# Rotary tables as 32 rows copied on chip, a third buffer for query halves, earlier query weights, and another end, in an eight-core attention and feed-forward layer

## The chip, the cores and the metric

The kernel runs on 8 cores of one Trainium2 chip. Each core computes one sequence of the batch on its own; the cores exchange nothing. The time of a run is the device time of the slowest core, in microseconds (us). TensorE is PE in the profile, VectorE DVE, ScalarE ACT, GpSimd POOL and SyncE SP. Most DMAs are issued from SP, those that convert float32 to bfloat16 from POOL.

## What is computed

For one core, with x of 2048 tokens by 1024 channels and 16 heads of 64:

```python
xn = (x - mean) / sqrt(var + 1e-5) * gamma
q, k, v = xn @ Wq, *split(xn @ Wkv)          # 16 heads of 64
q = rotary(q) / 8;  k = rotary(k);  kt = k @ W_bilinear[head]
a = softmax(q @ kt.T) @ v @ Wo
x1 = layernorm(x + a)
p  = x1 shifted by one token (zero first)
xr = mu_r * x1 + (1 - mu_r) * p;   xk = mu_k * x1 + (1 - mu_k) * p
out = layernorm(x1 + sigmoid(xr @ Wr.T) * (relu(xk @ Wk.T)**2 @ Wv.T))
```

## The kernel before

**Three stretches.** The code has one program per engine, and each walks the same lists of jobs (START, DURING, AFTER) in the same order. START (to about 170 us) normalises x and makes keys, queries and the first half of the values. DURING (to about 850 us) is the attention: 512 units of two score matmuls, an exponential on ACT (line 819) and the value and sum matmuls, with the output projection and the feed-forward of token quarters 0 to 2 put in between. AFTER is what is left when attention ends: the last head pair's division, the output projection, and the feed-forward of quarter 3.

**START.** `ln1 n` (n = 0 to 15) handles 128 tokens: DVE takes statistics (line 846) and centres (862), POOL makes the deviation (597, 600), ACT scales into `XNB` (755), SP transposes `XNB` into `XBF` by DMA and then loads x of n + 5 (478, 468). Five iterations later stands `v n`: 8 matmuls (1172), whose result ACT casts out of its PSUM bank (772). Between these stand the first rotary items. Item `it` is 256 channels by 512 tokens of keys or queries: jobs `e it` and `o it` (8 matmuls each, line 1196; even and odd rotary components), DVE multiplies by the tables of token quarter nt (`TAB[nt]`, lines 913 and 923) into `TROT` or `TROTE`, POOL combines to the halves `EO[it % 2]` (625). For a key item `b it` follows (PE 1208, ACT cast 782); for a query item SP moves the halves to `QT` with 8 DMAs (538). Items 0 to 6, 8 are keys of the first two quads, 7 and 9 their queries, then 10 to 13 keys and 14 queries, 15 to 18 keys and 19 queries. Jobs take the 8 PSUM banks in turn (`b` takes two), so each matmul group waits until the bank of some eight groups before has been read.

**What order sets.** Every engine's queue is in order. In START, `SP` loads table 0 between turns 2 and 3, the others after turns 6, 9 and 12. POOL loads the query weights `WQ[0]`, `WQ[1]` after item 5's halves (lines 629 to 632: they lie over memory that the transposes read, so POOL first waits for all sixteen), and `WQ[2]`, `WQ[3]` and the rest of the value weights after item 9. Before it writes `EO[it % 2]`, POOL waits until item it - 2 has been used (lines 615 to 619): by `b` if it was a key item, by the 8 DMAs' landing if it was a query item.

**AFTER.** `release` copies the last sums from PSUM (1055, 1056), `invert` takes reciprocals (1060), `spread` copies them in 8 pieces of 32 partitions (1068), DVE multiplies (1094), and PE finishes the output projection (1153). Statistics and normalisation follow (981, 846, 744). `t ch` transposes 128 channels of the quarter (1237); ACT copies them to `YTB` (789), POOL subtracts the shifted from the unshifted (695), DVE makes `XK` and `XR` (1045). The first four `k` jobs run together, channel by channel, as `XK` comes (1396). Then gates (`r`: PE 1259, ACT 809) and values (`w`: PE 1271, DVE 1023, 1029) of 4 token tiles in two halves, statistics (846, 856), deviation on POOL, normalisation on ACT (744) and the store.

## Time and profile before

| | |
|---|---|
| time of three runs | 952.87 us median (950.07 to 1057.99) |
| time of the profiled execution | 949.2 us |
| its span, slowest core (core 1) | 947.7 us |
| spans of the 8 cores | 938.3 to 947.7 us |
| busy: PE, ACT, DVE, POOL | 807.5, 643.0, 545.0, 304.7 us |
| START, DURING, AFTER on core 1 | about 170, 680, 97 us |

The span is what the profiler saw of the slowest core, from the first to the last instruction; 1.5 us of the execution's time lie around it. The median of the three runs is 3.7 us above the profiled execution. All rows below are of core 1.

### The profile page before, as it was taken

The numbers are of one execution on the slowest core, as the hardware profiler recorded it, in microseconds if no ns is written. First come the engines' busy times: TensorE is split into PE (matmuls) and PEld (weight loads), VectorE is DVE, ScalarE is ACT, GpSimd is POOL, SyncE is SP. The second block draws the span as 40 slices with busy tenths as digits, with TensorE's granted clock in tenths as the row PEclk, the third lists the DMA queues.
The fourth block names the chain that finished last, engine by engine and source line by source line (L and its number), as shares of the span: only waits on it lengthen the run. The fifth ranks groups of instructions, "written<-read, shape, count | busy, mean of one in ns | idle before, by whom it ended". The sixth has DMA issues, their size and how long they took to land.

```text
span 947.7 us, 21803 instructions; the slowest of 8 cores (938.3 to 947.7 us)
## 1 busy us (share of the span) xinstructions
PE 807.5 (85%) x7168; PEld 332.0 (35%) x7168; DVE 545.0 (58%) x982; ACT 643.0 (68%) x683; POOL 304.7 (32%) x371
## 2 busy tenths in 40 slices
PE   0699769999998979879998887999989899996794
PEld 0234323333333323333343333334333434432341
DVE  3595537354666644785456476634647764467743
ACT  1444325677776898887888779788988978871212
POOL 1155345200346402447212123321213342132422
PEclk9799979999999999999999999999999999998797
DMA  9994560000033143602232651133375417628002
GB/s 213 292 297 90 101 102 15 14 2 3 24 82 67 46 102 90 135 3 46 47 59 78 161 114 41 24 67 49 87 156 118 85 23 157 106 79 168 7 1 89
DMA packets 41810, 81.47 MB, mean 86 GB/s; under 512 B 22120, under 2 KB 27368, under 8 KB 36712
## 3 DMA queue, kind: packets, MB, share of 16 engines
q0 software_dynamic: 6656, 38.80, 23.4%
q1 hardware_dynamic: 35048, 41.27, 15.3%
q8 instruction: 64, 1.05, 0.5%
q14 instruction: 42, 0.34, 0.2%
HBM read 102.07 MB, written 8.39 MB: 117 GB/s over the span
## 4 chain that ended last, share of the span: by engine, by line
PE 58%; DVE 13%; issue 11%; ACT 7%; DMA 5%; POOL 4%; SPq 2%; DVEq 0%; POOLq 0%; ACTq 0%
PE psO L1323 9%; PE psA L1301 6%; ACT PB L819 6%; PE psG L1259 5%; PE psB L1301 4%; PE psF L1271 4%; PE psL L1333 4%; DVE RSP L1068 3%; PE psG L1153 2%; PE psF L1172 2%; PE psG L1196 2%; DVE XR L1045 2%; PE psG L1248 2%; PE psF L1248 2%; PE psF L1153 2%
## 5 line engine op out<-in xcount | busy, mean ns | idle before, releaser
L819 ACT ACTIVATE PB<-psA,CVEC 128x1024 bf16<-128x1024 f32 x256 | 288.2, 1126 | 118.4 <-PE psA L1301 113.0
L819 ACT ACTIVATE PB<-psB,CVEC 128x1024 bf16<-128x1024 f32 x256 | 287.0, 1121 | 0.0
L1323 PE MATMUL psO<-PB,VT 128*32 128x512 bf16 x2048 | 139.9, 388 | 4.2 <-DVE OST L1055 3.5
L1301 PE MATMUL psB<-QT,KTT 64*128 64x512 bf16 x512 | 100.1, 384 | 32.4 <-ACT PB L819 32.0
L1301 PE MATMUL psA<-QT,KTT 64*128 64x512 bf16 x512 | 101.2, 391 | 10.6 <-ACT PB L819 8.5
L625 POOL TENSOR_TENSOR EO<-TROT,TROT 128x512 bf16<-128x512 f32 x60 | 77.0, 1305 | 89.1 <-DVE TROT L923 71.8
L717 POOL TENSOR_TENSOR QT<-OST,RSP 128x512 bf16<-128x512 f32 x31 | 40.7, 1313 | 151.1 <-DVE RSP L1068 151.1
L1068 DVE COPY RSP<-RCP 32x256 f32<-32x256 f32 x256 | 83.4, 326 | 8.2
L1333 PE MATMUL psL<-PB,ONES 128*32 128x256 bf16 x2048 | 82.2, 276 | 0.0
L597 POOL TENSOR_SCALAR RS<-MV 128x1 f32<-128x1 f32 x48 | 16.7, 348 | 181.5 <-DVE MV L856 181.2
L1333 PEld LDWEIGHTS psL<-PB,ONES 128*32 128x32 bf16 x2048 | 55.7, 98 | 32.6 <-issue 2.1
L1323 PEld LDWEIGHTS psO<-PB,VT 128*32 128x32 bf16 x2048 | 43.9, 96 | 65.3 <-issue 42.9
L1301 PEld LDWEIGHTS psA<-QT,KTT 64*128 64x128 bf16 x512 | 25.2, 93 | 104.1 <-issue 103.9
L1060 DVE RECIPROCAL RCP<-RCP 128x256 f32<-128x256 f32 x32 | 55.8, 1745 | 0.9
L695 POOL TENSOR_TENSOR TMIX<-YTB 128x512 f32<-128x512 f32 x32 | 37.6, 1186 | 47.1 <-DVE YTB L999 20.7
L1301 PEld LDWEIGHTS psB<-QT,KTT 64*128 64x128 bf16 x512 | 31.2, 93 | 59.8 <-issue 52.4
L1259 PE MATMUL psG<-WF,XR 128*128 128x512 bf16 x192 | 50.1, 381 | 0.0
L1271 PE MATMUL psF<-WF,QT 128*128 128x512 bf16 x192 | 49.8, 381 | 0.0
L1055 DVE COPY OST<-psO 128x512 f32<-128x512 f32 x32 | 22.0, 686 | 48.3 <-PE psL L1333 48.3
L1023 DVE SCALAR_TENSOR_TENSOR GV<-GATE,psF 128x512 f32<-128x512 f32 x24 | 16.5, 687 | 57.8 <-PE psF L1271 45.2
L846 DVE BATCH_NORM_STATS2 BNS<-Y 128x6 f32<-128x512 f32 x64 | 44.1, 690 | 4.6 <-DVE Y L981 3.9
L681 POOL TENSOR_TENSOR QT<-TMIX 128x512 bf16<-128x512 f32 x32 | 33.0, 1041 | 36.6 <-DVE TMIX L1014 36.6
(268 smaller groups left out, 1174.2 us busy)
## 6 DMA issues: line engine op xcount, KB each, us to landing
XTL<-xres SPq DMA_DIRECT2D x16, 512.0 KB, 7.0
XRES<-xres SPq DMA_DIRECT2D x32, 256.0 KB, 4.0
out<-Y SPq DMA_DIRECT2D x16, 512.0 KB, 2.8
WF<-wr POOLq DMA_DIRECT2D x7, 1024.0 KB, 10.0
WF<-wvf POOLq DMA_DIRECT2D x7, 1024.0 KB, 9.8
WF<-wkf POOLq DMA_DIRECT2D x6, 1024.0 KB, 11.9
WF<-wo POOLq DMA_DIRECT2D x6, 1024.0 KB, 13.0
TAB<-tab SPq DMA_DIRECT2D x4, 1024.0 KB, 7.6
```

Of the source, the lines that this page charges most:

```text
L625: g.tensor_tensor(out=EO[it % 2][x][:], in0=tr[2 * x][:], in1=tr[2 * x + 1][:], op=op).then_inc(c_po, 1)
L717: g.tensor_tensor(out=cs(QT, blk % NPR, blk // NPR), in0=OST[:], in1=RSP[:], op=ALU.mult).then_inc(f_ntt, 1)
L819: s.activation(out=PB[u % (2 * NPV)][:], in_=SBANK[u % 2][:], func=AF.Exp, scale=f32(0.125), bias=CVEC[:, blk:blk + 1]).then_inc(f_exp, 1)
L846: v.bn_stats(out=BNS[b][:, 6 * h:6 * h + 6], in_=src).then_inc(l_st, 1)
L1060: v.reciprocal(out=RCP[:], in_=RCP[:]).then_inc(f_rc, 1)
L1068: v.tensor_copy(out=RSP[r:r + 32, c0:c0 + 256], in_=RCP[32 * q:32 * q + 32, :]).then_inc(f_sp, 1)
L1153: return t.matmul(bank(job), QT[:, lo:lo + 128], wf[:, 512 * ic:512 * ic + 512], start=(ic == 0), stop=(ic == NCH - 1))
L1259: ins = t.matmul(out, XR[:, lo:lo + 128], wf[:, 512 * cc:512 * cc + 512], start=(cc == 0), stop=(cc == NCH - 1))
L1271: ins = t.matmul(out, QT[:, lo:lo + 128], wf[:, 512 * cc:512 * cc + 512], start=(cc == 0), stop=(cc == NCH - 1))
L1301: ins = t.matmul(SBANK[u % 2][:, 512 * hh:512 * hh + 512], KTT[64 * hh:64 * hh + 64, 2048 * pr + 128 * kc:2048 * pr + 128 * kc + 128], QT[ ...
L1323: t.matmul(PSO[32 * q:32 * q + 32, :], VT[:, lo:lo + 32], PB[u % (2 * NPV)][:, 512 * (q // 2):512 * (q // 2) + 512], start=(kc == 0), stop ...
L1333: ins = t.matmul(PSL[32 * q:32 * q + 32, 0:256], ONES32[:], PB[u % (2 * NPV)][:, 256 * q:256 * q + 256], start=(kc == 0), stop=(kc == NTC ...
```

## The change

1. **Tables.** Each `TAB[nt]` is loaded as 32 rows (256 KB instead of 1 MB), and ACT copies these rows to partitions 32, 64 and 96, three copies a table: after `ln1` 5, 6, 7 for table 0, after `ln1` 9, 10, 11 for table 1, 12, 13, 14 for table 2, and after `v` 12, 13, 14 for table 3. DVE waits for all three (`c_tab`).
2. **Halves.** Query items write a third buffer `EO[2]`; key items alternate between the first two by key number. Only a query item waits for the DMAs of the query item before.
3. **Query weights** 0 and 1 are loaded after item 3's halves, with the same wait for the sixteen transposes ahead.
4. **Last head pair.** No copies out of PSUM: the reciprocal and the product read PSUM, and ACT makes four of the eight spread copies.
5. **Shift of quarter 3.** ACT writes bank times 1 - mu, one token on, into `YTB`, twice per channel tile (L833 of the changed kernel); DVE adds bank times mu (L1067 there) and puts in the first column; POOL has no part. A bank is now read until DVE's second operation is over (`wait_read` of `t`).
6. **Last tiles.** ACT normalises a tile one `w` job later, and the last tile is normalised on DVE in two halves, each stored on its own.

```diff
-        tabs.reshape(4, 128, NNT, 512).transpose(2, 1, 0, 3).reshape(NNT, 128, 2048))
+        tabs.reshape(4, 32, NNT, 512).transpose(2, 1, 0, 3).reshape(NNT, 32, 2048))
...
+        def halves(it):
+
+            if it >= NIS:
+                return EO[it % 2]
+            return EO[2] if ITEMS[it][0] == "q" else EO[KEY_INDEX[it] % 2]
...
-                y.dma_start(out=TAB[nt][:], in_=tab_h[nt]).then_inc(s_tab[nt], 16)
+                y.dma_start(out=TAB[nt][0:32, :], in_=tab_h[nt]).then_inc(s_tab[nt], 16)
...
-                    if it >= 2:
-                        if ITEMS[it - 2][0] == "k":
-                            g.wait_ge(c_b, KEY_INDEX[it - 2] + 1)
-                        else:
+                    quads = [QUAD_ITEM[qd] for qd in range(NQD)]
+                    if it >= NIS:
+                        g.wait_ge(c_b, len(KEY_INDEX))
+                        if it - 2 >= NIS:
                             wait_rows(g, it - 2)
+                    elif it in quads:
+                        if it > quads[0]:
+                            wait_rows(g, quads[quads.index(it) - 1])
+                    elif KEY_INDEX[it] >= 2:
+                        g.wait_ge(c_b, KEY_INDEX[it] - 1)
...
-                    if it == 5:
+                    if it == 3:
                         for i in range(4):
                             g.wait_ge(s_xt[i], 64)
...
+            COPIES = {("ln1", 5 + 4 * nt + k): (nt, k + 1) for nt in range(2) for k in range(3)}
+            COPIES |= {("ln1", 12 + k): (2, k + 1) for k in range(3)}
+            COPIES |= {("v", 12 + k, 0): (3, k + 1) for k in range(3)}
+
             def on(job):
+                act_on(job)
+                if job in COPIES:
+                    nt, k = COPIES[job]
+                    s.wait_ge(s_tab[nt], 16)
+                    s.copy(out=TAB[nt][32 * k:32 * k + 32, :], in_=TAB[nt][0:32, :]
+                           ).then_inc(c_tab, 1)
...
+                elif kind == "t" and job[1] == NNT - 1:
+                    ch, i = job[2], INDEX[job]
+                    s.wait_ge(t_mm, i + 1)
+                    s.wait_ge(t_d, 2 * i - 2 if ch >= 2 else 2 * NCH * (NNT - 1))
+                    s.wait_ge(t_com, 2)
+                    for x in range(2):
+                        s.mul(out=shifted(ch, x)[:, 1:512], in_=bank(job)[:, 0:511],
+                              mul=COM[x][:, ch:ch + 1]).then_inc(t_bs, 1)
...
-                elif kind == "w" and job[1] == NNT - 1 and job[2] == 1 and job[3] > 0:
-                    normalise(16 + 8 * job[1] + 4 + job[3] - 1, job[3] - 1)
+                elif kind == "w" and job[1] == NNT - 1 and job[2] == 1 and job[3] > 1:
+                    normalise(16 + 8 * job[1] + 4 + job[3] - 2, job[3] - 2)
...
+                    for x in range(2):
+                        v.tensor_copy(out=shifted(ch, x)[:, 0:1],
+                                      in_=BEG[x][:, ch:ch + 1]).then_inc(t_b0, 1)
+                    v.wait_ge(t_mm, i + 1)
+                    v.wait_ge(t_bs, 2 * ch + 2)
+                    for x, (mu, dst) in enumerate(((MUKC, XK), (MURC, XR))):
+                        v.wait_ge(t_b0, 2 * ch + x + 1)
+                        v.scalar_tensor_tensor(
+                            out=dst[:, 512 * ch:512 * ch + 512], in0=bank(job),
+                            scalar=mu[:, ch:ch + 1], in1=shifted(ch, x)[:, 0:512],
+                            op0=ALU.mult, op1=ALU.add).then_inc(t_d, 1)
...
+                elif kind == "t" and job[1] == NNT - 1:
+                    t.wait_ge(t_bs, 2 * job[2] + 2)
+                    t.wait_ge(t_d, 2 * INDEX[job] + 2)
```

The order of ACT in START, from the cast of `WK` to the fourth value tile, was this (L755 scales, L772 casts values, L763 and L766 cast weights):

```order
L755 ACTIVATE XNB_72<-XTL_60,RS_169 128x1024
L772 CAST VT<-psA 128x512
L755 ACTIVATE XNB_73<-XTL_61,RS_170 128x1024
L772 CAST VT<-psA 128x512
L755 ACTIVATE XNB_74<-XTL_62,RS_171 128x1024
L763 CAST WBB_110<-WBF_77 128x512
L763 CAST WBB_111<-WBF_78 128x512
L772 CAST VT<-psB 128x512
```

In the changed kernel the same place reads (L798 scales, L787 is the table copy, L815 casts values):

```order
L798 ACTIVATE XNB_72<-XTL_60,RS_171 128x1024
L787 COPY TAB_82<-TAB_82 32x2048
L815 CAST VT<-psA 128x512
L798 ACTIVATE XNB_73<-XTL_61,RS_172 128x1024
L787 COPY TAB_82<-TAB_82 32x2048
L815 CAST VT<-psA 128x512
L798 ACTIVATE XNB_74<-XTL_62,RS_173 128x1024
L806 CAST WBB_112<-WBF_77 128x512
L806 CAST WBB_113<-WBF_78 128x512
L787 COPY TAB_82<-TAB_82 32x2048
L815 CAST VT<-psB 128x512
```

Each copy stands behind the scaling of its `ln1` job and ahead of the cast of the value tile of five iterations before.

The order of ACT at the end of the kernel was this (L809 is a gate, L744 a normalisation of one token tile):

```order
L809 ACTIVATE GATE_128<-psA 128x512
L744 ACTIVATE Y<-Y,NM_172,RS_168 128x1024
L809 ACTIVATE GATE_127<-psB 128x512
L744 ACTIVATE Y<-Y,NM_173,RS_169 128x1024
L809 ACTIVATE GATE_128<-psO 128x512
L744 ACTIVATE Y<-Y,NM_174,RS_170 128x1024
L744 ACTIVATE Y<-Y,NM_175,RS_171 128x1024
```

In the changed kernel it reads (L860 a gate, L775 a normalisation):

```order
L860 ACTIVATE GATE_130<-psA 128x512
L860 ACTIVATE GATE_129<-psB 128x512
L775 ACTIVATE Y<-Y,NM_174,RS_170 128x1024
L860 ACTIVATE GATE_130<-psO 128x512
L775 ACTIVATE Y<-Y,NM_175,RS_171 128x1024
L775 ACTIVATE Y<-Y,NM_176,RS_172 128x1024
```

The normalisations have moved one gate back, and that of the last tile has gone to DVE.

## Rows read from the trace of the kernel before

**Rows 1.** Windows: stretch, length, busy time (x instructions) of each engine; PEclk, DMA, GB/s
```profile
120.00:140.00 20.00, 11.50 (x40) 3.75 (x38) 5.59 (x9) 4.03 (x8) 10.25 (x10) 0.76 0.71 121
170.00:840.00 670.00, 607.85 (x6214) 249.76 (x6214) 380.33 (x703) 550.51 (x553) 199.54 (x230) 0.99 0.34 71
```
**Rows 2.** PE's timeline in START: start us, duration us, what, idle before and releaser
```profile
39.22 3.57 PE L1172 MATMUL psB<-WVB,XBF 128*128 128x512 bf16 x8 [2.88 <-DMA XBF<-XNB]
...
69.79 1.89 PE L1172 MATMUL psL<-WVB,XBF 128*128 128x512 bf16 x8
...
77.34 1.89 PE L1172 MATMUL psB<-WVB,XBF 128*128 128x512 bf16 x8
...
98.95 5.30 PE L1196 MATMUL psB<-XBF,WQ 128*128 128x512 bf16 x16 [4.08 <-DMA WQ<-wq]
...
125.48 1.04 PE L1208 MATMUL psB<-EO,WBB 64*128 64x512 bf16 x4 [4.57 <-POOL EO L625]
...
136.29 0.37 PE L1208 MATMUL psG<-EO,WBB 64*128 64x512 bf16 x1 [3.93 <-POOL EO L625]
```
**Rows 3.** ACT's timeline in START
```profile
50.81 1.88 ACT L766 CAST VT<-WKF 128x2048 bf16<-128x2048 f32 x1
...
68.41 0.56 ACT L772 CAST VT<-psL 128x512 bf16<-128x512 f32 x1
...
75.82 0.57 ACT L772 CAST VT<-psB 128x512 bf16<-128x512 f32 x1
```
**Rows 4.** DVE's timeline in START
```profile
45.89 1.29 DVE L913 TENSOR_TENSOR TROT<-psO,TAB 128x512 f32<-128x512 f32 x2 [2.49 <-PE psO L1196]
...
63.54 1.23 DVE L913 TENSOR_TENSOR TROT<-psF,TAB 128x512 f32<-128x512 f32 x2
```
**Rows 5.** DMA issues of START: count, KB each, median us from issue to landing
```profile
TAB<-tab SPq DMA_DIRECT2D x4, 1024.0 KB, 7.6
```
**Rows 6.** SP's timeline: issues of table 0, and of the last three transposes
```profile
30.06 0.43 SPq L472 DMA_DIRECT2D TAB<-tab  x1
...
72.34 7.59 SPq L478 DMA_TRANSPOSE XBF<-XNB  x3
```
**Rows 7.** POOL's timeline in START
```profile
92.48 1.18 POOL L632 DMA_DIRECT2D WQ<-wq  x2
...
118.39 2.49 POOL L625 TENSOR_TENSOR EO<-TROT,TROT 128x512 bf16<-128x512 f32 x2 [5.49 <-DMA QT<-EO]
...
133.66 4.93 POOL L625 TENSOR_TENSOR EO<-TROT,TROT 128x512 bf16<-128x512 f32 x4 [8.33 <-DMA QT<-EO]
```
**Rows 8.** DVE's timeline at the end of attention
```profile
853.77 0.68 DVE L1055 COPY OST<-psO 128x512 f32<-128x512 f32 x1
...
854.89 1.75 DVE L1060 RECIPROCAL RCP<-RCP 128x256 f32<-128x256 f32 x1
856.75 2.64 DVE L1068 COPY RSP<-RCP 32x256 f32<-32x256 f32 x8
```
**Rows 9.** DVE's timeline in the shift of quarter 3: first, a middle and last operation
```profile
881.34 1.43 DVE L1045 SCALAR_TENSOR_TENSOR XK<-TMIX,MUKC,YTB 128x512 bf16<-128x512 f32 x1 [1.05 <-POOL TMIX L695]
...
886.36 1.52 DVE L1045 SCALAR_TENSOR_TENSOR XR<-TMIX,MURC,YTB 128x512 bf16<-128x512 f32 x1
...
897.42 0.74 DVE L1045 SCALAR_TENSOR_TENSOR XR<-TMIX,MURC,YTB 128x512 bf16<-128x512 f32 x1
```
**Rows 10.** PE's timeline: last transposes, first job after the shift, last matmuls
```profile
882.79 0.60 PE L1237 MATMUL psL<-IDF,Y 128*128 128x128 f32 x4
...
898.51 3.62 PE L1248 MATMUL psB<-XK,WL 128*128 128x512 bf16 x16
...
932.12 1.89 PE L1271 MATMUL psL<-WL,QT 128*128 128x512 bf16 x8
```
**Rows 11.** DVE's timeline in the last tile
```profile
938.30 0.69 DVE L1023 SCALAR_TENSOR_TENSOR GV<-GATE,psL 128x512 f32<-128x512 f32 x1 [3.22 <-ACT GATE L809]
```
**Rows 12.** ACT's timeline, the last normalisation
```profile
943.41 1.24 ACT L744 ACTIVATE Y<-Y,NM,RS 128x1024 f32<-128x1024 f32 x1 [0.29 <-POOL NM L605]
```

More of the change, by code:

```diff
@@ L333, in build_nc @@
     PRV = A("PRV", [128, 8], F32, offset=212800)
+    COM = [A(f"COM{x}", [128, 8], F32, offset=208320 + 32 * x) for x in range(2)]
+    BEG = [A(f"BEG{x}", [128, 8], F32, offset=208384 + 32 * x) for x in range(2)]
     PSA = nc.alloc_psum_tensor("psA", [128, 1024], F32)
@@ L439, in build_nc, with shifted, spread_of @@
         block = st.enter_context(nc.Block())
+        def shifted(ch, x):
+            return YTB[2 * (ch % 2) + x]
+        def spread_of(copy, q):
+            hh, c0 = q // 2, 256 * (q % 2)
+            for r in (64 * hh, 64 * hh + 32):
+                yield copy(out=RSP[r:r + 32, c0:c0 + 256], in_=RCP[32 * q:32 * q + 32, :])
+        def halves(it):
+            if it >= NIS:
+                return EO[it % 2]
+            return EO[2] if ITEMS[it][0] == "q" else EO[KEY_INDEX[it] % 2]
         def wait_rows(eng, it):
@@ L520, in store @@
                 row = 512 * j + 128 * tt
+                if j == NNT - 1 and tt == 3:
+                    for h in range(2):
+                        y.wait_ge(d_last, h + 1)
+                        y.dma_start(out=out_h[row:row + 128, 512 * h:512 * h + 512],
+                                    in_=ytile(tt, h)).then_inc(s_out[tt], 16)
+                    return
                 y.wait_ge(d_ap, 8 * j + 4 + tt + 1)
@@ L684, in on @@
                         load_wf(8 * j + 6 + dm // 4)
-                elif kind == "t":
+                elif kind == "t" and job[1] < NNT - 1:
                     _, j, ch = job
@@ L833, in act_program @@
                     on(job)
+            s.wait_ge(f_rc, NBLK)
+            s.wait_ge(f_ntt, NBLK - 1)
+            for q in range(2, 4):
+                for ins in spread_of(s.copy, q):
+                    ins.then_inc(f_sp, 1)
             for job in LATE + AFTER:
@@ L1078, in dve_program @@
             v.wait_ge(s_const, 32)
+            for x, mu in enumerate((MUKC, MURC)):
+                v.tensor_scalar(out=COM[x][:], in0=mu[:], scalar1=-1.0, op0=ALU.mult,
+                                scalar2=1.0, op1=ALU.add).then_inc(t_com, 1)
+            v.wait_ge(t_com, 2)
             for u in range(0, NU, NPV):
@@ L1089, in dve_program @@
                     spread(u // NTC - 1)
-            release(NBLK - 1)
-            invert(NBLK - 1)
-            spread(NBLK - 1)
+            v.wait_ge(f_pv, NU)
+            v.wait_ge(f_ntt, NBLK - 1)
+            v.reciprocal(out=RCP[:], in_=PSL[:, 0:256]).then_inc(f_rc, 1)
+            v.wait_ge(f_rc, NBLK)
+            for q in range(2):
+                for ins in spread_of(v.tensor_copy, q):
+                    ins.then_inc(f_sp, 1)
             v.wait_ge(f_sp, 8 * NBLK)
-            v.tensor_tensor(out=cs(QT, NPR - 1, NNT - 1), in0=OST[:], in1=RSP[:],
+            v.tensor_tensor(out=cs(QT, NPR - 1, NNT - 1), in0=PSO[:], in1=RSP[:],
                             op=ALU.mult).then_inc(f_ntt, 1)
```

56 lines of the change are left out of this document (40 added, 16 removed).

## The prediction

> **What bounds the kernel now.** I read the windows first, to see which stretch is bound by what. In attention ACT is busy 550.5 of 670 us, PE 607.9, at a granted clock of 0.99 [rows 1]: these two feed each other, and no edit touches an operation there, so I let the 670 us stand and only move them. In 120 to 140 us PE is busy 11.5 of 20 us and its clock is 0.76 [rows 1]. So I went on to the timelines of START and of the end, PE first, and looked in each for idle time before a row and its releaser.
>
> START has three waits of PE that matter. It waits 4.08 us for the query weights, and the 16 matmuls behind take 5.30 us [rows 2], where 16 at full clock take 3.62 [rows 10]; that is 1.7 us lost to the low clock (1.2 instead of 2.4 GHz) after an idle gap. It waits 4.57 and then 3.93 us for POOL's halves [rows 2], and POOL in turn stands 5.49 and 8.33 us until the query halves have landed in QT [rows 7]. Between 52 and 95 us PE runs without a gap.
>
> The end is a chain through all engines. DVE's last division runs from 853.77 to 860.2 [rows 8]. The shift takes DVE from 881.34 to 898.16 [rows 9], 2.1 us for each of 8 channel tiles; an XR beside POOL's subtraction takes 1.52 us [rows 9], one without it 0.74 [rows 9]. Last, PE is through at 934.0 [rows 10], but DVE starts the last gate product at 938.30, having waited 3.22 us for ACT's gate [rows 11], which stood in ACT's queue behind a normalisation; the last normalisation ends at 944.65 [rows 12] and the span 3.05 later.
>
> **The table rows and copies.** Three of four megabytes of table traffic go. Table 0 is issued at 30.06 [rows 6], and the transpose and the x tiles that lie behind it in SP's queue feed PE's wait at 39.22 [rows 2]. What that saves is not to be had: DVE's first rotary product, at 45.89 [rows 4], now also waits for three copies on ACT. The nearest row for one copy of 2048 float32 columns is the cast of 2048 float32 columns, 1.88 us, and the next instruction starts 1.8 after it [rows 3]; the rows copied are a quarter of the partitions, which I take to change nothing. Bounds: half of it (0.9) and double (3.6). A full table lands 7.6 us after issue [rows 5], so at 37.7; with a quarter of the bytes I take about 5, so 35. Then ACT, which scales x tile 5 until 36.1, does copy 1 to 37.9, value cast and tile 6 to 39.4, copy 2 to 41.2, tile 7 and two weight casts to 43.7, copy 3 to 45.5. That is the time at which DVE has its product from PE anyway: 0. If the rows land at 37.7, +1.6.
>
> The sizing of the transfer can be read otherwise. By the Trainium skill, page "SBUF — State Buffer", on DMA port swizzle, 32 neighbouring partitions reach 8 of the 16 ports, so that such a transfer runs at half the rate, and the fixed part of about 2 us stays; an estimate by its 27.2 GB/s a port is 1.2 us for 256 KB instead of 0.6, which would take the sum up by half a microsecond. No row here is a load of this shape.
>
> Copies 4 to 9 then sit ahead of value casts in a queue whose casts are already late. ACT reads value tile 7's bank from 68.41 [rows 3] and PE refills that bank at 69.79 [rows 2]; value tile 9's at 75.82 [rows 3], refilled at 77.34 [rows 2]. There is under 1 us of cover, and each copy uses it up. Working ACT's queue forward with 1.8 for a copy, 1.05 for a scaling and 0.5 for a cast, and DVE's product for table 1 held until copy 6 at 65.1 (it was at 63.54 [rows 4]), the cast of tile 7 ends at 72.9, PE stands from 70.1 to 72.95, and tile 9's cast ends at 80.9, so that PE is 3.7 late at 81.0 instead of 77.34. In half of such gaps the clock falls, +0.9 in the mean. From there the dense stretch carries 3.7 us of lateness to the query items: 94.9 + 3.7 = 98.6.
>
> **The query weights.** They are issued at 92.48 [rows 7] and PE starts on them at 98.95 [rows 2], so 6.5 us to land. Now POOL reaches them after item 3, when the sixteen transposes are in. The last are issued until 79.93 [rows 6]; with ACT late the last goes out about 4 us later, at 84, and lands by 87. Issue at 87, landing at 93.5, before PE wants them at 98.6. The wait of 4.08 and the 1.7 of low clock go; the copies' 3.7 come. **Net -2.1**, plus 0.9 for the gap at 70: -1.2. Behind the waiting POOL stand item 4's halves, which `b 4` wants at 92.1; they are done by 90.5.
>
> **The third buffer.** Item 9 is a query item and waits for item 7's landing as before (118.39 [rows 7]), only earlier by what the query items are earlier; the 4.57 of PE stays. Item 11 is a key item and no longer waits for item 9's landing at 133.66 [rows 7]; POOL can start it as soon as item 10 is done at 125.4. PE's 3.93 [rows 2] goes, and with it a second stretch at the low clock behind it, at 1.7 as after the first gap, and 0.5 from the same wait at item 16. **-6.1.** If PE's clock had not fallen, -4.4. START together: -7.3; attention starts that much earlier and is not changed.
>
> **Last division.** Two copies out of PSUM go (853.77 to 854.89, 1.1 us), four of eight spread copies go to ACT (2.64 / 2 = 1.3) [rows 8], which has been idle; the product stays. **-2.3** (less -0.3 if ACT's four are slower than DVE's).
>
> **The shift.** ACT writes two scaled copies a tile, 0.5 us each; DVE does two operations from PSUM, 0.69 each like the gate product, which also takes one operand from PSUM [rows 11], and two of one column. With the wait between dependent operations I take 1.5 a tile, bounds 1.3 and 2.1 (no gain). `XK` of the last tile is then ready at 891.7. But there is something later than that: the four first `k` jobs write the banks of tiles 0 to 3, and these are now read until DVE's XR of tile 3, about 886.4; before, ACT's copy freed them at 882.4. PE, idle since 883.4 [rows 10], then has 32 matmuls, 6.9 us, and starts cold, 1.7 more in half of the cases: 893.6 to 895.4 instead of 898.51 [rows 10]. I take 894.4: **-4.1** (-5.1 to -3.1; 0 if DVE needs 2.1).
>
> **The last tiles.** The gates of tiles 2 and 3 no longer stand behind a normalisation. DVE has PE's last result at 934.0 [rows 10] instead of 938.30 [rows 11]: -4.3. Then product, statistics and sum, statistics of the last half, deviation on POOL as before. The normalisation of 1.24 on ACT [rows 12] becomes two of about 0.45 on DVE, without POOL's third operation: -0.7. Two stores in place of one cost an issue of SP's. **-5.0** (-4.3 to -5.5).
>
> **The sum.** -7.3 - 2.3 - 4.1 - 5.0 = -18.7 against the profiled execution's 949.2: 930.5. The median of the three runs is 3.7 above that execution and its lowest 0.9 above; I let the forecast stand on the execution.
>
> **Rivals.**
> (a) The ACT copies cost more than the gap takes up: rows late by 1.6, copies of 2.4 us, the clock low. Nine copies lie ahead of the query items, 9 x 0.6 = 5.4, and 1.6: 7 us, 937.5. For it: ACT's casts have less than 1 us of cover [rows 2, 3]. Against: the cast of the same width has 1.88 [rows 3].
> (b) Slower than before: a copy that takes double (3.6). Twelve copies, each 1.8 longer, all on the path since the gap is used up: +21.6, 952.1. It decides against the change from 1.8 + 18.7 / 12 = 3.4 us a copy. A second read of the width or a slow change of partition would do it; no row of ACT shows either.
> (c) The shift does not get faster: PE's late start on the `k` jobs and DVE at 2.1 a tile give nothing, 934.6. Against: POOL's part, beside which XR doubles, is gone.
> (d) More than the sum: less DMA traffic lets x and the transposes in sooner, PE's wait of 2.88 at 39.22 goes with its low clock (3.57 for 8 matmuls [rows 2]), and the copies cost half (0.9): nine copies give back about 6: 924.5. For it: the wait is for a transpose issued right behind table 0. Against: DVE waits for copy 3 on ACT.
>
> **How the numbers follow.** The forecast, 0.50; (a) 0.20; (b) 0.03; (c) 0.12; (d) 0.15. Range 922 to 940: from below (d) to above (a). Two per cent, about what a measurement of this kernel can tell from no change, lies at 930.2 to 933.8 by which run of before one takes. The forecast lies on that edge and goes two to one to faster, since the median of before is above the profiled run; (d) is faster; (a) and (c) within it, (b) within it or slower. Faster 0.52, same 0.45, slower 0.03.
>
> **What would show it.** ACT's copy rows at 1.8 to 1.9 us; DVE's first rotary product near 45.7; PE with a gap near 70 and none for the query weights; POOL's halves of item 11 right behind those of item 10; attention starting near 164.5 (172); the last product of attention 2.3 sooner in relation to PE; DVE's pairs in the shift 1.5 us apart, PE's first `k` matmul behind the fourth pair; no gate waiting behind a normalisation. The prediction is wrong if the copies take over 3 us, if attention starts later than 168, or if the shift still takes 16 us.

## The result and the profile after

| | before | after |
|---|---|---|
| median of all runs | 953.74 us (4 runs, from 950.07) | 956.14 us (4 runs, from 937.52) |
| ratio | | 0.9851, 95% interval 0.9819 to 0.9883 |
| profiled execution | 949.2 us | 937.52 us |
| span of its slowest core | 947.7 us (core 1) | 936.0 us (core 5) |
| attention starts, ends on that core | 171.71, 850.02 us | 166.86, 849.28 us |

Two of the four runs after had one die at a low clock, and the ratio and all means over runs below leave such runs out. The change takes 14 us off, 1.5% (0.0149 x 953). In the two profiled executions it is 11.7 us, since that of before was a quick one. I had forecast 18.7 us off the profiled execution.

All timeline rows here have the columns of rows 2 and are, where nothing else is said, of core 5. The windows of after, with the columns of rows 1:

```profile
120.00:140.00 20.00, 15.02 (x69) 5.46 (x68) 9.79 (x16) 6.80 (x13) 12.56 (x12) 0.91 0.74 121
170.00:840.00 670.00, 610.48 (x6213) 249.95 (x6215) 379.95 (x702) 548.28 (x550) 197.22 (x228) 0.98 0.34 71
```

PE is busy 15.0 of 20 us where it was 11.5 and its clock is 0.91 instead of 0.76 [rows 1]. In attention its clock is 0.98 instead of 0.99; what such a small difference goes with is told under "The clock in attention".

ACT in START, where the copies are (L787), and two weight casts that stand between them (L806, L809):

```profile
35.90 1.90 ACT L787 COPY TAB<-TAB 32x2048 f32<-32x2048 f32 x1
...
42.94 1.13 ACT L806 CAST WBB<-WBF 128x512 bf16<-128x512 f32 x2
44.09 1.90 ACT L787 COPY TAB<-TAB 32x2048 f32<-32x2048 f32 x1
...
50.03 1.15 ACT L798 ACTIVATE XNB<-XTL,RS 128x1024 bf16<-128x1024 f32 x1 [3.43 <-DVE XTL L918]
51.09 1.88 ACT L809 CAST VT<-WKF 128x2048 bf16<-128x2048 f32 x1
...
65.38 1.90 ACT L787 COPY TAB<-TAB 32x2048 f32<-32x2048 f32 x1
...
71.39 1.15 ACT L798 ACTIVATE XNB<-XTL,RS 128x1024 bf16<-128x1024 f32 x1 [2.52 <-DVE XTL L918]
72.57 1.90 ACT L787 COPY TAB<-TAB 32x2048 f32<-32x2048 f32 x1
74.49 0.59 ACT L815 CAST VT<-psL 128x512 bf16<-128x512 f32 x1
```

DVE's first products for tables 0 and 1 then wait for the third copy of each; between them is the centring of an x tile (L918), for which ACT's scaling at 50.03 waits:

```profile
46.16 1.29 DVE L970 TENSOR_TENSOR TROT<-psO,TAB 128x512 f32<-128x512 f32 x2 [5.39 <-ACT TAB L787]
...
48.56 1.27 DVE L918 SCALAR_TENSOR_TENSOR XTL<-XTL,MV,GAMB 128x1024 f32<-128x1024 f32 x1
...
67.52 1.29 DVE L970 TENSOR_TENSOR TROT<-psF,TAB 128x512 f32<-128x512 f32 x2 [3.40 <-ACT TAB L787]
```

PE in START:

```profile
53.11 3.35 PE L1295 MATMUL psA<-XBF,VT 128*128 128x512 bf16 x8 [5.50 <-ACT VT L809]
...
75.43 2.48 PE L1271 MATMUL psL<-WVB,XBF 128*128 128x512 bf16 x8 [2.91 <-ACT VT L815]
77.71 3.03 PE L1295 MATMUL psF<-XBF,VT 128*128 128x512 bf16 x8
...
102.13 3.63 PE L1295 MATMUL psB<-XBF,WQ 128*128 128x512 bf16 x16
...
127.57 0.87 PE L1307 MATMUL psB<-EO,WBB 64*128 64x512 bf16 x4 [4.89 <-POOL EO L656]
...
166.86 0.39 PE L1400 MATMUL psA<-QT,KTT 64*128 64x512 bf16 x2 [2.05 <-DVE NRM L1001]
```

The wait of 4.08 for the query weights is gone, and their 16 matmuls take 3.63 instead of 5.30 [rows 2]. Of the two waits for halves one is left. POOL shows why: the weights go out at 88.21 instead of 92.48, and items 10 and 11 are done in one piece.

```profile
88.21 1.18 POOL L663 DMA_DIRECT2D WQ<-wq  x2 [3.44 <-DMA XBF<-XNB]
...
120.49 2.49 POOL L656 TENSOR_TENSOR EO<-TROT,TROT 128x512 bf16<-128x512 f32 x2 [5.83 <-DMA QT<-EO]
...
124.94 4.92 POOL L656 TENSOR_TENSOR EO<-TROT,TROT 128x512 bf16<-128x512 f32 x4
```

The end, DVE's queue first: the division, then the first and the fourth pair of the shift and the last operation of it (compare rows 8 and 9), then the last gate product and the last tile's normalisation (rows 11):

```profile
853.02 1.75 DVE L1184 RECIPROCAL RCP<-psL 128x256 f32<-128x256 f32 x1
854.88 1.22 DVE L453 COPY RSP<-RCP 32x256 f32<-32x256 f32 x4
856.70 0.69 DVE L1190 TENSOR_TENSOR QT<-psO,RSP 128x512 bf16<-128x512 f32 x1 [0.60 <-ACT RSP L453]
...
877.64 0.75 DVE L1067 SCALAR_TENSOR_TENSOR XK<-psF,MUKC,YTB 128x512 bf16<-128x512 f32 x1 [5.36 <-ACT YTB L833]
878.30 0.74 DVE L1067 SCALAR_TENSOR_TENSOR XR<-psF,MURC,YTB 128x512 bf16<-128x512 f32 x1
...
883.02 0.74 DVE L1067 SCALAR_TENSOR_TENSOR XR<-psA,MURC,YTB 128x512 bf16<-128x512 f32 x1
...
889.32 0.74 DVE L1067 SCALAR_TENSOR_TENSOR XR<-psL,MURC,YTB 128x512 bf16<-128x512 f32 x1
...
926.77 0.69 DVE L1103 SCALAR_TENSOR_TENSOR GV<-GATE,psL 128x512 f32<-128x512 f32 x1 [1.20 <-PE psL L1370]
...
931.46 1.00 DVE L1121 TENSOR_SCALAR Y<-Y,MV,RS 128x512 f32<-128x512 f32 x2 [1.19 <-POOL RS L626]
```

PE behind the shift (compare rows 10):

```profile
884.12 0.38 PE L1495 MATMUL psF<-XK,WL 128*128 128x512 bf16 x1 [3.69 <-DVE XR L1067]
...
891.03 3.62 PE L1347 MATMUL psB<-XK,WL 128*128 128x512 bf16 x16
```

**Where the 11.7 us lie.** From one slowest core to the other, START gives 4.85 us (171.71 to 166.86), attention takes 4.1 back (678.3 to 682.4 us long), and from the last exponential on 10.95 come (97.7 to 86.7). A table over all cores of a profile says how far this rests on which core is looked at. All columns but the last are means over the 8 cores of one profiled execution, read from the starts of rows and, for the last exponential, from its end; "mean span" is the mean over cores and over runs.

| | first product with second keys | first with query weights | attention starts | attention lasts | last exponential to end | mean span |
|---|---|---|---|---|---|---|
| before | 49.9 | 95.8 | 167.0 | 678.0 | 97.7 | 944.8 |
| after | 51.8 | 101.2 | 166.1 | 679.7 | 87.7 | 933.3 |
| tables in full | 51.3 | 94.2 | 158.5 | 682.5 | 88.5 | 927.8 |

In the mean START brought 0.9 us. Core 1 of before, on which I read every row, began attention 4.7 us later than the mean core.

How far one profile can be trusted is shown by kernels with the same START. Tables in full and the three variants of it in runs 10 to 12 have the second keys' product at 51.3, 49.5, 49.8 and 49.8 us, the first query-weight product at 94.2, 94.1, 92.3 and 93.1, the start of attention at 158.5, 159.2, 156.9 and 158.1, and attention lasts 682.5, 679.7, 680.8 and 679.9. So a mean over the cores of one profile moves by about 2 us by itself, and the row of tables in full is the one with the longest attention.

### The profile page after: what moved, and what is told of

The parts are those of the page before. It is cut to its first block, busy times and chain, and to the rows that moved or that the text cites. A ratio compares the mean times of both kernels' runs of the same rounds, so it can differ in the third digit from the quotient of the medians.

```text
span 936.0 us, 21864 instructions; the slowest of 8 cores (930.2 to 936.0 us)
## 1 busy us (share of the span) xinstructions
PE 802.6 (86%) x7168; PEld 330.8 (35%) x7168; DVE 539.5 (58%) x982; ACT 673.2 (72%) x706; POOL 296.0 (32%) x363
## 3 DMA queue, kind: packets, MB, share of 16 engines
q8 instruction: 64, 1.05, 0.5%
## 4 chain that ended last, share of the span: by engine, by line
PE 60%; DVE 11%; issue 11%; ACT 10%; POOL 4%; DMA 3%; SPq 1%; DVEq 0%; ACTq 0%; POOLq 0%
PE psO L1422 10%; ACT PB L870 7%; PE psA L1400 6%; PE psB L1400 5%; PE psG L1358 5%; PE psL L1432 4%; PE psF L1370 4%; DVE RSP L453 3%; DMA XTL<-xres 2%; PE psG L1295 2%; PE psG L1252 2%; PE psF L1271 2%; PE psF L1295 2%; PE psG L1347 2%; PE psF L1347 2%
## 5 line engine op out<-in xcount | busy, mean ns | idle before, releaser
L1422 PE MATMUL psO<-PB,VT 128*32 128x512 bf16 x2048 | 142.1, 392 | 4.7 <-DVE OST L1143 3.9
L1400 PEld LDWEIGHTS psB<-QT,KTT 64*128 64x128 bf16 x512 | 31.1, 93 | 59.5 <-issue 51.8
L1370 PE MATMUL psF<-WF,QT 128*128 128x512 bf16 x192 | 49.8, 381 | 0.0
L726 POOL TENSOR_TENSOR TMIX<-YTB 128x512 f32<-128x512 f32 x24 | 27.5, 1159 | 38.0 <-DVE YTB L1079 12.7
```

The lines of the kernel that those rows point to most:

```text
L1370: ins = t.matmul(out, QT[:, lo:lo + 128], wf[:, 512 * cc:512 * cc + 512], start=(cc == 0), stop=(cc == NCH - 1))
L1400: ins = t.matmul(SBANK[u % 2][:, 512 * hh:512 * hh + 512], KTT[64 * hh:64 * hh + 64, 2048 * pr + 128 * kc:2048 * pr + 128 * kc + 128], QT[ ...
L1422: t.matmul(PSO[32 * q:32 * q + 32, :], VT[:, lo:lo + 32], PB[u % (2 * NPV)][:, 512 * (q // 2):512 * (q // 2) + 512], start=(kc == 0), stop ...
```

## The experiments

The twelve runs were timed in three rounds (1 to 4, 5 to 8, 9 to 12), each ratio against the kernel before in the same round. "Mean" of a run below is again a mean over cores.

**1. Tables in full.** The change without its first part:

```diff
-                y.dma_start(out=TAB[nt][0:32, :], in_=tab_h[nt]).then_inc(s_tab[nt], 16)
+                y.dma_start(out=TAB[nt][:], in_=tab_h[nt]).then_inc(s_tab[nt], 16)
-            COPIES = {("ln1", 5 + 4 * nt + k): (nt, k + 1) for nt in range(2) for k in range(3)}
+            COPIES = {}
```

> The changed kernel with the tables loaded in full (128 rows, 1 MB each) and no copies on ACT; third buffer, early query weights and new end stay. Copies theory (the nine copies ahead of the query items delay ACT's casts and DVE's products and so PE): PE's stand near 72 to 75 us goes, the query items start near 95 instead of 101 to 102 on most cores, attention starts on the mean of the cores 6 to 7 us earlier than in the changed kernel (166.1), near 159.5; ratio to before 0.977 to 0.980. Traffic rival (what the copies cost, the three megabytes less give back, so the full load is as slow): attention starts at 165 to 167, ratio 0.984 to 0.987.

932.56 us, ratio 0.9795 (0.9764 to 0.9826), 5.4 us less than with the copies (0.9851 - 0.9795, times 953). The two intervals just touch, but no run of this kernel took more than 934.6 us and none of the changed kernel less than 937.5. The first part of the change is a loss, as the copies theory has it. The first query-weight product starts at 94.2 instead of 101.2 in the mean, so the copies cost 7.0 us there and 7.6 at the start of attention (7.8 and 7.9 against the mean of the four profiles with full tables).

**2. Two copies a table.** 32 rows to the next 32, then 64 rows to the next 64, at the second and third of the three places:

```diff
+                    n = 32 * k
+                    s.copy(out=TAB[nt][n:2 * n, :], in_=TAB[nt][0:n, :]).then_inc(c_tab, 1)
```

> The changed kernel with two copies a table instead of three (rows 0 to 31 to 32 to 63, then rows 0 to 63 to 64 to 127), so eight instead of twelve copies; all else stays. Copies theory: a copy of 64 partitions takes the same 1.9 us, a third of the lag goes, attention starts 2 to 3 us earlier than in the changed kernel on the mean of the cores, ratio 0.981 to 0.983. Rival (a copy's cost goes by rows, 64 rows take 3.8): no gain, ratio 0.985. Traffic rival: no gain either, but the copy rows all show 1.9 us.

939.71 us, 0.9855 (0.9815 to 0.9895): nothing, although ACT does 4 copies (7.6 us) less, and attention starts at 165.8 in the mean instead of 166.1. My theory missed here. The outcome is that of the traffic rival, which run 1 rules out. A copy of 64 rows takes 1.90 us as one of 32 does. Core 0's DVE rows show what has stayed:

```profile
44.03 1.29 DVE L972 TENSOR_TENSOR TROT<-psO,TAB 128x512 f32<-128x512 f32 x2 [4.35 <-ACT TAB L790]
...
66.38 1.29 DVE L972 TENSOR_TENSOR TROT<-psF,TAB 128x512 f32<-128x512 f32 x2 [3.39 <-ACT TAB L790]
```

The last copy of a table stands where it stood, behind the third scaling, and DVE waits for it as long. So the total of ACT's copy time is not the cost.

**3. Only the new end**: full tables, `EO[it % 2]` and the query weights behind item 5 as before.

```diff
-                    if it == 3:
+                    if it == 5:
```

> Only the new end: tables in full, no copies, two buffers for halves, query weights after item 5, as before. Attention should start as in before (mean of the cores 167.0), and from the last exponential to the end 11 us should go, as between the two kernels' profiles: ratio 0.9885. If the new end gained only in the slowest core's record, the ratio is above 0.992.

944.48 us, 0.9912 (0.9882 to 0.9941), between the 0.9885 that I expected and the rival's 0.992. The end saves 8.4 us (0.0088 x 953), attention starts as before (167.3), and the stretch from the last exponential on is 88.8 us instead of 97.7, 8.9 less; in the profile of after it was 10.0 less, mainly because PE's clock fell at the `k` jobs on four cores there and on all eight here (below).

**4. Only the new START**: all of the change up to attention, the end as before (the edits of runs 10 to 12, together).

> Only the new START: tables as 32 rows with three ACT copies each, third buffer, early query weights; division, shift and last tiles as before. If the mean over the cores tells the truth (attention started 167.0 before and 166.1 after) the ratio is 0.996 to 1.000; if the slowest core's 171.7 to 166.9 tells it, 0.994; by the prediction's 7.3 us it would be 0.992. Here the copies and the rest of START should cancel almost wholly.

947.11 us, 0.9942 (0.9923 to 0.9962), 5.5 us faster, as I expected if the slowest core tells the truth. With the 8.4 of run 3 that makes 13.9 of the 14.2 us of the whole change. The mean core gains little of it: its span is 942.7 instead of 944.8. But the slowest core, which is what is timed, comes from 950.9 to 945.3, and the distance between slowest and quickest shrinks from 13.3 to 5.5 us (all means over runs). In the profiled execution the eight spans lie between 940.2 and 944.8 us.
**5. Full tables, no third buffer.**

```diff
-            return EO[2] if ITEMS[it][0] == "q" else EO[KEY_INDEX[it] % 2]
+            return EO[it % 2]
```

> Tables in full and all else of the change, but the query halves go back to the two buffers that key items share (EO[it % 2], with the waits of before). Theory: the third buffer is worth what the stretch from the first query-weight product to the first attention product shortened by, 71.2 to 64.4 us in the mean over cores, so 6.9 us; that stretch comes back to 70 to 71 us, and of the 6.9 some 4 to 6 reach the end, since attention itself ran about 3 to 4 us shorter where it began later: median 937.5 against 932.6 with the third buffer (938 to 939 if attention does not react). Rival: the wait for the query weights alone had held those items, and the buffer is worth under 2 us: 932.6 to 934.5, the stretch stays near 65 us.

939.51 us, 0.9841 (0.9818 to 0.9864): 4.4 us of loss against run 1 (0.0046 x 953), and the stretch from the first query-weight product to attention goes from 64.4 to 71.1 us, as in the kernel before (71.2). POOL stands again for a landing, and PE a second time behind it:

```profile
127.20 4.92 POOL L652 TENSOR_TENSOR EO<-TROT,TROT 128x512 bf16<-128x512 f32 x4 [9.02 <-DMA QT<-EO]
```

```profile
118.33 1.04 PE L1300 MATMUL psB<-EO,WBB 64*128 64x512 bf16 x4 [4.21 <-POOL EO L652]
129.82 0.58 PE L1300 MATMUL psG<-EO,WBB 64*128 64x512 bf16 x1 [5.44 <-POOL EO L652]
```

The theory stands: 6.7 us in the stretch, of which 4.4 reach the end by the ratios. The median itself is 2 us above the 937.5 that I gave. Attention is 3.9 us shorter here than in run 1's profile (678.6 to 682.5), but only 1.1 to 2.2 shorter than in the other three profiles with full tables.

**6. Full tables, query weights behind item 5.**

```diff
-                    if it == 3:
+                    if it == 5:
```

> Tables in full and all else of the change, but the query weights are loaded behind key item 5 again instead of behind item 3. Theory: with tables in full the first query item comes at 94.2 us and the weights land 6.7 us after an issue near 92, so the wait of 4 to 5 us ahead of the first query-weight product is back, and TensorE's clock is low behind it on most cores: that product starts 3 to 5 us later than 94.2, attention 3 to 5 us later than 158.5, and the median is 935 to 937. Rival: the third buffer lets the later query items catch up, so attention starts no more than 1 us later and the median stays at 932.6 to 933.6.

937.47 us, 0.982 (0.9793 to 0.9847), 2.4 us above run 1 by the ratios. The wait is back:

```profile
94.08 3.61 PE L1293 MATMUL psB<-XBF,WQ 128*128 128x512 bf16 x16 [3.07 <-DMA WQ<-wq]
```

and on core 3:

```profile
98.97 5.30 PE L1293 MATMUL psB<-XBF,WQ 128*128 128x512 bf16 x16 [4.09 <-DMA WQ<-wq]
```

The wait is 2.9 to 4.1 us long, and behind it the clock fell on four of the eight cores (5.30 us or more for the 16 matmuls) and stayed up on the other four (3.61). The product starts 2.1 us later in the mean (96.2), less than the 3 to 5 that I expected, and attention 3.1 later (161.6), with the low clock behind the product in it; the time was above the range I gave (937.5 against 935 to 937). So the place of the load is worth 2 to 3 us by one profile of each and by ratios whose intervals overlap.

**7. The third copy sooner.** As many copies, but the third behind the second and not behind the next scaling:

```diff
+            for nt, at in enumerate((5, 9, 12, 12)):
...
+                COPIES[one] = COPIES.get(one, []) + [(nt, 1)]
+                COPIES[two] = COPIES.get(two, []) + [(nt, 2), (nt, 3)]
```

> The changed kernel with as many copies of as many rows, but the third copy of each table stands right behind the second instead of behind the next scaling (table 0 behind scalings 5, 6, 6; table 1 behind 9, 10, 10; table 2 behind 12, 13, 13; table 3 likewise between the casts of V). Theory A (where the last copy stands sets the cost): VectorE's waits of 5.39 and 3.40 us for a table fall by about 2 us each, the first product with the second keys starts 1.5 to 2.5 us sooner than 51.8, the first query-weight product 3 to 4 us sooner than 101.2 (97 to 98), and the median is 935 to 936 (0.982 of before). Theory B (ScalarE's 23 us of copies delay its scalings and the transposes behind them, wherever they stand): the first query-weight product stays at 100.5 to 102 and the median at 938 to 939.5.

935.9 us, 0.9802 (0.9776 to 0.9827), 4.7 us better than the changed kernel. DVE's waits of 5.39 and 3.40 us become 2.40 and 1.55 on core 5 (over the eight cores, 4.62 to 5.60 becomes 1.42 to 2.82 for table 0):

```profile
40.97 1.29 DVE L972 TENSOR_TENSOR TROT<-psO,TAB 128x512 f32<-128x512 f32 x2 [2.40 <-ACT TAB L789]
...
59.02 1.29 DVE L972 TENSOR_TENSOR TROT<-psF,TAB 128x512 f32<-128x512 f32 x2 [1.55 <-ACT TAB L789]
```

The second keys' product is at 49.0 instead of 51.8 in the mean, the first query-weight product at 97.8 instead of 101.2. Theory A holds: 2.8 of the 3.4 us are there already at the second keys' product. With run 2: here the cost of the copies is decided by what stands ahead of the last one of a table, not by how many there are. It is not gone, though. Against run 1 the first query-weight product is still 3.6 us late (97.8 to 94.2) and the mean span 3.2 us longer (931.0 to 927.8), even if the ratios of the two (0.9802 and 0.9795) can't be told apart.

**8. Table 0 in full, tables 1 to 3 copied.**

```diff
-                y.dma_start(out=TAB[nt][0:32, :], in_=tab_h[nt]).then_inc(s_tab[nt], 16)
+                y.dma_start(out=TAB[nt][0:32 if nt else 128, :],
+                            in_=tab_h[nt][0:32 if nt else 128, :]).then_inc(s_tab[nt], 16)
```

> Table 0 is loaded in full and not copied, tables 1 to 3 are loaded as 32 rows and copied as in the changed kernel. It splits the cost of the copies, 7.0 us at the first query-weight product in the mean over cores, into table 0's part and the others'. Theory A (the wait for table 0 and the cold clock behind it are the larger part): the product with the second keys starts at about 50 and the first query-weight product at 96 to 97. Theory B (each table costs what its three copies push back behind them, 1.5 to 2 us): the first query-weight product at 99 to 100. Median by A 934 to 935.5, by B 936.5 to 937.5.

933.44 us, 0.9777 (0.9754 to 0.9801). The intervals of this, of run 7 and of run 1 overlap, so that these three best kernels are not told apart. The time is below the 934 that theory A gave at the least. The first query-weight product is at 97.1, 4.0 sooner than after, so table 0's three copies carry about half of the 7.0 to 7.8 us and the other nine the rest. The wait for table 1 is as long as it was, 3.39 or 3.40 us on every core; here on core 5:

```profile
62.86 1.29 DVE L973 TENSOR_TENSOR TROT<-psF,TAB 128x512 f32<-128x512 f32 x2 [3.40 <-ACT TAB L789]
```

**9. Both, table 0 in full and the third copies sooner.** The edits of runs 7 and 8.

> A version put together from two runs: table 0 loaded in full and not copied, tables 1 to 3 as 32 rows with the third copy right behind the second. Table 0 in full brought the first query-weight product to 97.1 us, the sooner third copies brought it to 97.8, from 101.2. Theory (the two are largely separate: one acts ahead of the product with the second keys, the other behind it): 95 to 96 us, and a median of 930.5 to 932.5 (ratio 0.975 to 0.977). Rival (both take away the same wait, and attention gives back what starts sooner): 933 to 934.5 (0.978 to 0.979), as with table 0 in full alone.

934.83 us, 0.9834 (0.9812 to 0.9856), with the first query-weight product at 98.5. Both expectations missed: for tables 1 to 3 alone, the sooner copies are no gain (97.1 without them). In both runs the second keys' product is at 50.2, so the difference lies behind it. PE shows a reason:

```profile
62.35 2.84 PE L1276 MATMUL psG<-WVB,XBF 128*128 128x512 bf16 x8 [2.38 <-ACT VT L819]
64.99 2.66 PE L1300 MATMUL psA<-XBF,WK 128*128 128x512 bf16 x8
```

Two copies in a row hold up the cast behind them, and PE waits for it, 2.25 to 2.40 us on every core where run 8 has 0.3 to 0.5, and 2.61 once more where run 8 has 2.91. On five of the eight cores it goes on at a lower clock (2.84 and 2.66 us here for 8 matmuls that take 1.89 at full clock). What run 7 gained was table 0's place.

**10, 11, 12. The three parts of the end, taken out one at a time**, each from the kernel of run 1. The shift of the last quarter as before:

```diff
-                elif kind == "t" and job[1] < NNT - 1:
+                elif kind == "t":
```

> Tables in full and all else of the change, but the shift and mix of the last token tile are done as before (one evacuation by ScalarE, the last column by GpSimd, the mix on VectorE). Read in the mean over cores: start of the first XK operation to the first k product is 17.2 us before the change and 15.1 with full tables, and from the first output addition to XK 20.4 before and 19.5 after. Theory: the shift's part is the sum of these two, 3.0 us, so that they come back to 17.2 and 20.4 and the median is 935.6 (ratio 0.983); the division and the tail don't move. Rival (the one that the prediction priced at 4.1): 4.1 us with the clock, 936.7 or more.

The last tile normalised on ACT, stored in one piece, and ACT's other normalisations one `w` job sooner:

```diff
-                if j == NNT - 1 and tt == 3:
-                    for h in range(2):
-                        y.wait_ge(d_last, h + 1)
```

> Tables in full and all else of the change, but the last tile's normalisation is one ScalarE operation over 1024 columns, and one store of the whole tile follows. Theory: from the end of TensorE's work to the end of the span goes from 9.5 back to 13.6 us, all of it at the very end where nothing can hide it: median 936.7 (ratio 0.984). Rival: part of the 4.1 us is the spacing of the stores by the queue, and it costs 2 us or less (934.6).

The last division as before:

```diff
-            v.reciprocal(out=RCP[:], in_=PSL[:, 0:256]).then_inc(f_rc, 1)
+            release(NBLK - 1)
+            invert(NBLK - 1)
+            spread(NBLK - 1)
```

> Tables in full and all else of the change, but the last softmax division is done as before: the product is evacuated to OST first, VectorE makes all eight copies of the spread. Theory: from the last exponential to the first output addition goes from 8.9 back to 11.0 us, and the intervals behind it stay, so the median is 934.7 (ratio 0.9817). Rival: the shift's tiles behind it run against other work of VectorE at that place, and the loss is under 1 us (933.4).

| taken out | time | ratio | last exponential to end | against run 1 (88.5) |
|---|---|---|---|---|
| shift | 936.12 | 0.9838 (0.9821 to 0.9855) | 92.0 | +3.5 |
| last tiles | 935.79 | 0.9839 (0.9819 to 0.9858) | 92.2 | +3.7 |
| division | 936.14 | 0.9834 (0.9810 to 0.9859) | 90.9 | +2.3 |

Run 1 and these three were timed on different chips, and the ratios of each reach 2 us to either side, so I read the parts from the stretch: 3.5 + 3.7 + 2.3 = 9.5 us, against 9.1 for the whole (97.7 to 88.5, before rounding). The sum has its own uncertainty: the same new end takes 87.4 to 88.8 us in the means of nine profiles, by the number of cores whose clock falls at the `k` jobs (3 to 8 of 8), and in run 1's it fell on all. Sections of the stretch are steadier. From the last exponential to the first output addition it takes 11.0 us with the old division and 8.9 with the new, from there to the first XK 20.4 before and 19.5 in run 1, from the first XK to the first `k` product of the second group 17.2 before and about 15 with the clock down or 13.4 with it up, and from there to the end 49.1 before and 45.0. With the clock down that is 2.1, 3.0 for the shift and 4.1, together 9.2. As times, the shift's undoing came near what I expected (936.1 for 935.6), that of the last tiles lay between theory and rival (935.8), and that of the division cost more than either (936.1 for 934.7), which its section of the stretch doesn't show. Where the shift is undone DVE has its doubled operations again:

```profile
871.83 0.73 DVE L1131 SCALAR_TENSOR_TENSOR XK<-TMIX,MUKC,YTB 128x512 bf16<-128x512 f32 x1
872.49 1.52 DVE L1131 SCALAR_TENSOR_TENSOR XR<-TMIX,MURC,YTB 128x512 bf16<-128x512 f32 x1
```

## Why the prediction came out as it did

The forecast was 930.5 us, and 937.5 was measured. The time is that of my rival (a), but not by the causes that I named for it: copies take 1.90 us and not 2.4, and copy 1 did not wait for its rows (35.90, no idle time ahead). That the figures agree is chance: START gave less than forecast, attention took 4.1 us that nothing in the forecast provides for, and only the end came out near its terms. I had given 0.52 to a gain clear of two per cent (by my own shares it should have been 0.48) and 0.45 to less; 1.5% is less. Step by step:

- **A copy.** Forecast 1.8, bounds 0.9 and 3.6: measured 1.90. That a quarter of the partitions changes nothing holds, and rival (b) falls. The rows landed 5.2 us after issue (median of the four in START's list of DMA issues), and I had taken 5. By the Trainium skill, page "SBUF — State Buffer", the part on the DMA port swizzle, such a load has half the rate; what it would add (half a microsecond) made no difference here, because the first copy stands behind a scaling.
- **"The time at which DVE has its product from PE anyway: 0."** On the core compared this came true (46.16 instead of 45.89), and it was the wrong core to read it from. PE's products of that place were late on core 1; in the mean the second keys' product was at 49.9 before and at 51.8 after. Run 1 alone would leave only 0.5 of that to the copies (51.3), but the three other profiles with full tables have 49.5 to 49.8, and in all four PE waits for the cast ahead of that product no longer than before (1.88 us at most, against 3.35 to 5.50 after). Run 8 puts about half of the cost of the copies on table 0. DVE stands in order behind its wait: the centring of the next x tile comes late, ACT's scaling waits 3.43 us for it, the cast of the second keys comes behind that, and PE waits 5.50 us.
- **"PE stands from 70.1 to 72.95 ... 3.7 of lateness to the query items: 98.6."** This is the term that failed: 102.13. The gap comes ahead of the job where I put it, value tile 7, but it ends at 75.43, with a low clock behind it (2.48 and 3.03 us). I had worked ACT's queue forward with 1.8, 1.05 and 0.5, as though its inputs were always there. Its scalings wait for DVE, DVE for the third copy, and the third copy stands behind a scaling: copy 6 ended at 67.28 and not at 65.1, the next scaling waits 2.52 us for DVE behind it, and the cast of tile 7 comes at 74.49, behind that scaling and copy 7. Runs 2 and 7 show this ring: fewer copies at the same place change nothing, the same number with the third sooner gives 3.4 us back. The price is not one per copy, as rivals (a) and (b) had it. On the core compared the product is 3.5 us later than forecast; against the kernel with full tables the copies cost 7.0 us in the mean where I had 3.7 and 0.9 for the clock.
- **The query weights.** Issue forecast at 87, was 88.21; no wait and full clock. The effect of the edit by itself is 2 to 3 us (run 6).
- **The third buffer.** -6.1 forecast, and with the 1.7 of low clock ahead 7.8 between the first query-weight product and attention. That stretch went from 72.8 to 64.7 on the cores compared, 8.0; run 5 has 6.7 in the mean. Item 9 waits for its landing as before (5.83), item 11 not at all.
- **START, -7.3.** It was -4.85 on the slowest cores: of the 3.5 us by which the first query-weight product was late, 0.9 were in the forecast as the price of a fallen clock, and 0.2 came back behind it; 2.4 are missing. In the mean over cores it was -0.9. My sign for it, attention starting no later than 168, held on the core compared (166.86), though core 0 of the same profile began at 168.86. What the timed maximum gained came by another way, which I had not thought of: the cores became more even (run 4). The spread of the cores at the start of attention was 9.3 us before and 5.7 after. Without the third buffer it is 9.9 (run 5) and 10.6 (run 3), with it 3.6 to 8.0 in eleven profiles. The rows show why: the wait for the halves that the third buffer removes lasts 2.5 to 5.9 us by core in the kernel before, and the stretch from the first query-weight product to attention 69.5 to 73.8; after it is 63.9 to 65.7. For the query weights this isn't shown. Their wait is uneven too (2.8 to 4.1 us before), but with the load late the spread is 8.0 (run 6), and run 10 has 7.7 with the load early.
- **Attention "is not changed".** This is the second miss, 4.1 us on the cores compared and 1.7 in the mean. How much of it the change causes stays open: profiles of one and the same START differ by up to 2.8 us in the mean length (679.7 to 682.5 with full tables). See below.
- **The division.** -2.3 forecast, -2.1 by the rows: the first output addition is at 8.88 behind the last exponential instead of 10.97. ACT's four copies take 1.68 where DVE's take 1.22, and DVE waits 0.60 for them.
- **The shift.** -4.1 (-5.1 to -3.1), and 4.7 on the core compared, where the clock stayed up (37.6 to 32.9 us from the first output addition to the first `k` product of the second group); with the clock down it is 3.0. (886.4 and 6.9 make 893.3 and not 893.6, a slip of 0.3 in my working.) The pairs are 1.57 us apart (1.5 forecast), PE waits for the fourth XR and starts at 884.12, and its 32 matmuls take 6.91 (6.9). From the first XK to the first `k` product of the second group it takes 13.4 us on the four cores whose clock stays up and 15.0 on the four where it falls, against 17.2 before; run 10 gives 3.5. The half of cases that I took for the clock came true in this profile, while in those of runs 1, 2, 3 and 5 it fell on all eight cores. No XR takes 1.52 now, all 16 operations take 0.74 or 0.75. POOL is idle beside them, and they read one operand from PSUM where it was SBUF; no run separates the two, but the old form takes 0.74 too where POOL is idle [rows 9]. The Trainium skill, page "SBUF — State Buffer", section "SBUF: two separate sides", states of the port pair that VectorE and GpSimd share that one operation holds it until it ends. Run 10 agrees: the XR beside POOL's subtraction takes 1.52 us, the XK without it 0.73.
- **The last tiles.** -5.0 forecast, -4.2 measured, from the first `k` product of the second group to the end of the span. The gate product follows PE's last result (926.53) at 926.77, so 4.06 of 4.3 is there. The rest, forecast at -0.7, is -0.2 (9.4 to 9.23 from gate product to end): the normalisation starts 0.4 us sooner behind the gate product and takes 1.00 us on DVE against ACT's 1.24, but from its end to the end of the span it is 3.54 us instead of 3.05, with two store issues in a row (1.21 us) in place of one.

## The clock in attention

What I had not expected is that the length of attention depends on the execution by several us. Here is a place in it where PE has next to nothing to do for 2 us and then runs at half clock, with full tables on core 1 and in the kernel before on core 4 (windows of 2 us, columns of rows 1):

```profile
396.00:398.00 2.00, 0.12 (x5) 0.09 (x2) 2.00 (x3) 1.69 (x3) 0.85 (x1) 1.00 0.00 0
398.00:400.00 2.00, 2.00 (x18) 0.69 (x22) 2.00 (x5) 1.17 (x2) 1.06 (x1) 0.69 0.01 4
400.00:402.00 2.00, 2.00 (x26) 0.94 (x18) 2.00 (x6) 0.95 (x1) 0.00 (x0) 0.50 0.00 0
```

```profile
404.00:406.00 2.00, 0.14 (x2) 0.17 (x2) 2.00 (x4) 1.61 (x3) 0.76 (x1) 1.00 0.00 0
406.00:408.00 2.00, 2.00 (x18) 0.61 (x21) 2.00 (x4) 1.25 (x2) 1.35 (x1) 0.63 0.00 0
408.00:410.00 2.00, 2.00 (x26) 0.94 (x18) 2.00 (x6) 0.87 (x1) 0.00 (x0) 0.52 0.00 0
```

The clock falls at about a dozen places, always the same ones (most often near 235, 351, 392, 515, 559 and 699 us behind the start of attention), and each core of each execution falls at some of them: 2 to 5 places before, 3 to 7 after, 4 to 7 in run 1 and 3 to 6 in the other profiles with full tables. I read PEclk in windows of 1 us through attention on all 8 cores of all 14 profiles and took the clock that was missing as time (a window at half clock is half a us), 3.4 to 13.7 us a core; the mean is 6.2 before, 10.0 after and 12.8 in run 1. Against the length of attention that has a correlation of 0.95 over these 112 cores, with 0.64 us of length for each us missing. With the start of attention the length has one of -0.39: later starts tend to shorter attention, 0.18 us for each us. So by these profiles a gain in START comes through to about four fifths on average. This is a correlation and not a cause shown: the runs that start attention at another time also do other work in START, and no run moves only the start. Which places fall is not settled either.

## What to carry to other kernels

- Before work goes to an engine with little slack, follow the ring: if the engine's own inputs wait for something that waits for the new work, it isn't the duration of the new work that counts but the place of its last piece. Here twelve copies of 1.9 us put the first query-weight product back by 7.0 us, eight of them by as much (6.6), and twelve with the third one place sooner by 3.6.
- The slowest core is a maximum over cores that wait unequally. Read a step from several cores before calling it hidden or bare; an edit can pay by making the cores alike while the mean core gains 2 us of 945.
- A stretch "that no edit touches" isn't a constant where PE has gaps: here it took between 676.5 and 683.3 us by core and execution, and its length went with the low-clock stretches in it. Profile a kernel more than once before you put a difference of that size down to an edit.
